# Two fused layers on eight cores: where GroupNorm's mean of squares, its scale and two high halves are computed

## The chip, the cores and the metric

The kernel runs on all 8 cores of one Trainium2 chip. Each core computes two of the sixteen images and talks to no other core. The metric is the device time of the slowest core in microseconds; the profile is that of the slowest core. TensorE, VectorE, ScalarE, GpSimd and SyncE are called PE, DVE, ACT, POOL and SP in the rows.

## The reference

```python
def _gn(v, G=32, eps=1e-5):            # 32 groups of 8 channels
    g = v.reshape(B_, G, C_ // G, H_, W_)
    m = jnp.mean(g, axis=(2, 3, 4), keepdims=True)
    s = jnp.var(g, axis=(2, 3, 4), keepdims=True)
    return ((g - m) / jnp.sqrt(s + eps)).reshape(v.shape)

# x: (16, 256, 64, 64) float32
x = x + _L0_conv_ref(_gn(x), ...)      # RMSNorm, 1x1 to qkv, linear attention, 1x1, RMSNorm
x = x + _L1_conv_ref(_gn(x), ...)      # 1x1 to 768 channels, depthwise 5x5, grouped 1x1,
                                       # relu linear attention, 1x1, BatchNorm
```

GroupNorm stands ahead of both layers. It needs, for each group of 8 channels, the mean and the variance over 8 x 4096 values; the normalised input then goes into 1x1 convolutions, that is, into matmuls over the 256 channels.

## The kernel before

An image lies as X, 128 partitions x KT=2 halves of the channels x N=4096 pixels, in NC=8 chunks of C=512 pixels. The code is written by hand, one instruction stream for each engine, with semaphores between them; within an engine the instructions run in the order of the code. Matmuls of the projections are done with f16 numbers split into a high half (the value rounded to f16) and a low half (the rest). XN[:, c, 0] is the high half of chunk c and XN[:, c, 1] its low half.

GroupNorm's statistics are computed four times, with a running number called count: 1 for layer 0 of image 0, 2 for layer 1 of image 0, 3 for layer 0 of image 1 (while layer 1 of image 0 finishes) and 4 for layer 1 of image 1. The steps are:

- stats (L1035): VectorE forms the moments of each chunk as soon as the chunk is there.
- moments (L1049 to L1058): VectorE aggregates them (L1054, L1055) into mean and variance of each channel (MV), copies the means into G4 (L1056), squares them (L1057) and adds the variance (L1058), so that G4 holds mean and mean of squares.
- gavg (L1400 to L1403): TensorE multiplies G4 by g8, a 128x128 matrix that averages groups of 8 channels, in f32, into PSUM bank 7.
- variance (L1060 to L1066): VectorE copies the averages out (L1064), squares the mean (L1065) and subtracts (L1066).
- rstd (L752 to L757): ScalarE forms the reciprocal root as exp(-0.5 ln(v + eps)) (L755, L757) in RS.
- affine_map (L1068 to L1073): VectorE multiplies RS by a constant (L1071; 1.0, or XS1 = 64 in counts 2 and 4) and forms NBI = -mean x RS (L1072).

Each small VectorE instruction waits for the one before it, by s_dchain.

Behind counts 2 and 4 the input of layer 1 is made. For chunks 0 and 1 ScalarE writes the high half straight from X (high1, L772, two instructions a chunk), and the f32 value is formed beside it in HB: by VectorE for chunks 0 and 2 (BY_DVE, L1383), by GpSimd for the others (affine, L604). For the other chunks ScalarE rounds HB into the high half (L781). low1 (L1116) on VectorE subtracts the high half from HB. HB and CT are one memory, so HB's rows are named CT. VectorE's order behind NBI is: chunk 0 of HB, low1(0), low1(1), chunk 2 of HB, low1(2), low1(3), and then its part of the projections.

project_first (L1545) is TensorE's first work of layer 1: block 1 for chunks 0 and 1 (16 matmuls on the high halves, 8 on the low), block 2 for chunks 2 and 3. It waits for s_hi1 (high halves) and s_lo1 (low halves). ScalarE's L871, VectorE's L1137 and TensorE's L1569 are the projections that follow. At the end of each half of the heads (PAIRS = 2) the part finish on VectorE and TensorE interleaves the last matmuls (L1499, L1678) with VectorE's L1101, L1106 and L1252; for count 3 moments runs just ahead of it and variance at its start.

Of the kernel before, what the change touches and what calls it, by code (L numbers as in the profile page):

```python
# [29 lines left out]
KT = CH // P  # L30
C = 512
NC = N // C
# [42 lines left out]
CI, CONE, CG8, CM8, CMGT, CTS, CSEL = (128 * j for j in range(7))  # L75
CROW = CSEL + 128
CSC = CROW + 32
E_RMS, E_DEN, E_GN, L_XS0, L_RMS, CNUM = range(6)


def constants():

    a = np.zeros((P, CSC + CNUM), np.float32)
    r = np.arange(P)
    a[:, CI:CI + P] = r[:, None] == r
    a[:, CONE:CONE + P] = 1.0
    a[:, CG8:CG8 + P] = (r[:, None] // 8 == r // 8) / 8.0
    place = 4 * (r // 32) + 2 * (r % 32 // 16) + r % 2
    a[:, CM8:CM8 + P] = place[:, None] == place

    head, row, chan = r // 32, r % RB, r % 64 // RB
    a[:, CMGT:CMGT + P] = (head[:, None] == head) & (row[:, None] == row)
    a[:, CTS:CTS + P] = chan[:, None] == chan
    for g in range(4):
        mine = (chan // D1 == g % 2)[:, None]
        a[:, CSEL + 32 * g:CSEL + 32 * g + 32] = mine & ((2 * chan + g // 2)[:, None] == np.arange(32))
    a[:, CROW:CROW + 32] = row[:, None] == np.arange(32) % RB
    a[:, CSC:] = [1e-12, 1e-15, 1e-5, math.log(XS0), math.log(CH ** 0.5)]
    return a


# [4 lines left out]
def two_layers(nc, x, cst, w0t, vecs, woutt, w1t, pwp, dwp, wpd, wpa, out):  # L106

    ctx = ExitStack()
    with ctx:
# [201 lines left out]
        s_yt = sem("s_yt")  # L311
        s_pad = sem("s_pad")
        s_hi1 = sem("s_hi1")
        s_lo1 = sem("s_lo1")
        s_h1 = sem("s_h1")
        s_h1v = sem("s_h1v")
# [420 lines left out]
        def _(act):  # L737
# [14 lines left out]
            def rstd(count):  # L752

                act.wait_ge(s_gvar, count)
                act.activation(RS[:, :], G4[:, 2, :], ACT.Ln, bias=const(E_GN)).then_inc(s_gln, 1)  # L755
                act.wait_ge(s_gln, count)
                act.activation(RS[:, :], RS[:, :], ACT.Exp, scale=-0.5).then_inc(s_grs, 1)  # L757

            def rms(buf, c, img, bank, ready, ln, inv, used, uses, shift):

# [6 lines left out]

            def high1(img, c):

                if c < 2:  # L770
                    for k in range(KT):
                        ins = act.activation(XN[:, c, 0, k, :], X[:, k, c * C:(c + 1) * C], ACT.Identity, scale=RS[:, k:k + 1],  # L772
                                             bias=NBI[:, k:k + 1])
                    ins.then_inc(s_hi1, 1)
                    return
                if c in BY_DVE:
                    act.wait_ge(s_h1v, KT * (img * len(BY_DVE) + BY_DVE.index(c) + 1))
                else:
# [172 lines left out]
        def _(dve):  # L951
# [89 lines left out]
                return X[:, k, c * C:(c + 1) * C]  # L1041


            LINKS = 7

            def step(ins, value):
                ins.then_inc(s_dchain, 1)
# [2 lines left out]
            def moments(count):  # L1050
# [2 lines left out]
                gate(dve, s_bn, count * KT * NC)  # L1053
                V.bn_aggr(MV[:, 0, :], ST[:, 0, :, :].rearrange("p a b -> p (a b)")).then_inc(s_dchain, 1)  # L1054
                step(V.bn_aggr(MV[:, 1, :], ST[:, 1, :, :].rearrange("p a b -> p (a b)")), done + 2)  # L1055
                step(V.tensor_copy(G4[:, 0, :], MV[:, :, 0]), done + 3)  # L1056
                step(V.tensor_tensor(G4[:, 1, :], MV[:, :, 0], MV[:, :, 0], ALU.mult), done + 4)  # L1057
                V.tensor_tensor(G4[:, 1, :], MV[:, :, 1], G4[:, 1, :], ALU.add).then_inc(s_gin, 1)  # L1058

            def variance(count):  # L1060

                done = (count - 1) * LINKS + 4
                dve.wait_ge(s_gavg, count)
                step(V.tensor_copy(G4[:, 0:2, :], PS[:, 7, 0:4].rearrange("p (a b) -> p a b", a=2)), done + 1)  # L1064
                step(V.tensor_tensor(G4[:, 2, :], G4[:, 0, :], G4[:, 0, :], ALU.mult), done + 2)  # L1065
                V.tensor_tensor(G4[:, 2, :], G4[:, 1, :], G4[:, 2, :], ALU.subtract).then_inc(s_gvar, 1)  # L1066

            def affine_map(count, scale):  # L1068

                dve.wait_ge(s_grs, count)  # L1070
                step(V.tensor_scalar(RS[:, :], RS[:, :], scale, None, ALU.mult), count * LINKS)  # L1071
                V.scalar_tensor_tensor(out=NBI[:, :], in0=G4[:, 0, :], scalar=-1.0, in1=RS[:, :], op0=ALU.mult,  # L1072
                                       op1=ALU.mult).then_inc(s_gn, 1)  # L1073

# [9 lines left out]
            moments(1)  # L1084
            across(0, 1, 1)
            variance(1)
            affine_map(1, 1.0)
            split_w0()
            vectors()
            weight_maxima()  # L1090
# [17 lines left out]

            def low1(img, c):

                dve.wait_ge(s_hi1, img * NC + c + 1)
                if c == 0:
                    dve.wait_ge(s_h1v, KT * (img * len(BY_DVE) + 1))
                if c == 1:
# [120 lines left out]
            def finish(img, pp, last):  # L1235
# [6 lines left out]
                for c in range(2, NC + 3):  # L1242
# [19 lines left out]
                    if 4 <= c + 1 < NC:  # L1262
                        normal(pp, c + 1)
                    if last and c == 3:
                        affine_map(img * 2 + 3, 1.0)

            def low0(img, c):

# [73 lines left out]
            for img in range(IMAGES):  # L1342
# [32 lines left out]

                moments(img * 2 + 2)
                variance(img * 2 + 2)
                affine_map(img * 2 + 2, XS1)
                dve.wait_ge(s_gn, img * 2 + 2)
                dve.wait_ge(s_x1, (img + 1) * NC)  # L1380
                for c in BY_DVE:
                    for k in range(KT):
                        V.tensor_scalar(HB[:, c % NH, k, :], X[:, k, c * C:(c + 1) * C], RS[:, k:k + 1], NBI[:, k:k + 1], ALU.mult,  # L1383
# [11 lines left out]
        def _(pe):  # L1395
# [4 lines left out]
            def gavg(count):  # L1400

                pe.wait_ge(s_gin, count)
                MM_(PS[:, 7, 0:4], g8, G4[:, 0:2, :].rearrange("p a b -> p (a b)"), start=True, stop=True).then_inc(s_gavg, 1)  # L1403

            def total(sums, img, c, bank, ready, signal, used, ring):

# [123 lines left out]
            def project_first(img):  # L1530
# [4 lines left out]
                for c in range(NC // 4):  # L1535
                    for b in range(2):
                        if b == 0:
                            pe.wait_ge(s_hi1, img * NC + 2 * c + 2)
                        else:
                            pe.wait_ge(s_lo1, img * NC + 2 * c + 2)  # L1540
                        for n in range(RB):
# [277 lines left out]
```

## Time and profile before

| | us |
|---|---|
| median of 3 runs | 904.98 (904.19 to 907.15) |
| the profiled execution | 905.59 |
| its span on the slowest core, core 7 | 903.3 |
| spans of the eight cores | 894.4 to 903.3 |
| TensorE matmuls busy | 761.5 (84%) |
| TensorE weight loads busy | 445.5 (49%) |
| VectorE busy | 675.1 (75%) |
| ScalarE busy | 467.5 (52%) |
| GpSimd busy | 277.0 (31%) |

Busy shares are averages over the whole span; TensorE's matmuls are pipelined and their ends are modelled. The chain of work that ended last is followed back from the last instruction to what released each step. A granted clock of 1.00 is 2.4 GHz, one of 0.50 is 1.2 GHz. Times in rows are counted from the start of the span.

### The profile page before, as it was taken

How to read it: one execution, taken by the hardware profiler on the slowest of the kernel's cores; microseconds unless marked ns; L12 is line 12 of the kernel's file. 1: busy time of each engine (PE TensorE's matmuls, PEld its weight loads, DVE VectorE, ACT ScalarE, POOL GpSimd, SP SyncE). 2: the span in 40 equal slices, each digit the busy share in tenths (PEclk: the TensorE clock that was granted, in tenths of full speed). 3: DMA queues.
4: the chain of work that ended last, by engine and by line, in shares of the span. 5: the costliest groups of instructions: out<-in, count | busy, mean ns of one | idle time of the engine just before them, and what ended most of it. 6: DMA issues, size and time to landing. Idle time of an engine off the chain costs nothing.

```text
span 903.3 us, 27131 instructions; the slowest of 8 cores (894.4 to 903.3 us)
## 1 busy us (share of the span) xinstructions
PE 761.5 (84%) x11810; PEld 445.5 (49%) x11810; DVE 675.1 (75%) x1080; ACT 467.5 (52%) x730; POOL 277.0 (31%) x303
## 2 busy tenths in 40 slices
PE   0588793998998999898788979589989899999986
PEld 0256442464545646444455754245644464655455
DVE  4899667767777756799686993876786785767776
ACT  0687593645347443133567846564443764422473
POOL 0769977300142000014237713680001500001420
PEclk9999796999999999999898997889999999999999
DMA  8142340026642022783137200002356200256516
GB/s 248 60 130 52 98 147 1 7 68 143 145 128 61 1 53 78 203 241 100 36 94 217 88 3 0 0 1 68 90 134 174 78 6 1 69 126 160 135 36 186
DMA packets 58181, 82.72 MB, mean 92 GB/s; under 512 B 6864, under 2 KB 35280, under 8 KB 57040
## 3 DMA queue, kind: packets, MB, share of 16 engines
q1 hardware_dynamic: 58064, 80.99, 33.5%
q8 instruction: 94, 1.54, 0.7%
q14 instruction: 23, 0.19, 0.1%
HBM read 31.06 MB, written 13.11 MB: 49 GB/s over the span
## 4 chain that ended last, share of the span: by engine, by line
PE 61%; DVE 22%; issue 7%; ACT 4%; DMA 2%; POOL 2%; SPq 1%; DVEq 0%; ACTq 0%; POOLq 0%
PE PS L1651 14%; PE PS L1569 12%; DVE CT L1127 6%; PE PS L1678 4%; PE PS L1516 4%; PE PS L1749 4%; PE PS L1499 3%; PE PS L1758 3%; PE PS L1483 2%; PE PS L1593 2%; PE PS L1442 2%; DVE ST L1035 2%; PE PS L1636 2%; PE PS L1526 2%; DMA XN<-in_x 1%
## 5 line engine op out<-in xcount | busy, mean ns | idle before, releaser
L1651 PE MATMUL PS<-CT,CW 64*32 64x512 f16 x5760 | 179.1, 380 | 19.4 <-issue 10.5
L703 POOL TENSOR_TENSOR OQ<-OQ,DN 128x512 f32<-128x512 f32 x24 | 32.5, 1354 | 416.9 <-ACT DN L904 416.9
L1127 DVE COPY CT<-CT 32x2176 f16<-32x2176 f16 x192 | 152.1, 792 | 8.7 <-DMA CT<-QKV 3.0
L1651 PEld LDWEIGHTS PS<-CT,CW 64*32 64x32 f16 x5760 | 80.7, 92 | 90.5 <-issue 35.6
L1569 PE MATMUL PS<-XN,W 128*128 128x512 f16 x528 | 115.3, 379 | 4.3 <-DVE QKV L1137 3.3
L1137 DVE SCALAR_TENSOR_TENSOR QKV<-PS,QKV 128x512 f16<-128x512 f32 x96 | 65.3, 690 | 48.7 <-ACT QKV L871 48.7
L871 ACT ACTIVATE QKV<-PS 128x512 f16<-128x512 f32 x96 | 56.9, 597 | 72.0 <-PE PS L1569 67.2
L1569 PEld LDWEIGHTS PS<-XN,W 128*128 128x128 f16 x528 | 51.0, 98 | 68.0 <-DVE QKV L1137 4.8
L1499 PE MATMUL PS<-QS_SPLIT,PD 128*128 128x512 f32 x192 | 56.9, 437 | 10.7 <-ACT QS_SPLIT L801 4.2
L897 ACT ACTIVATE KTb<-PS 128x512 f32<-128x512 f32 x32 | 19.1, 596 | 87.7 <-PE PS L1593 87.7
L597 POOL TENSOR_TENSOR CT<-QKV 128x512 f32<-128x512 f16 x32 | 41.3, 1306 | 64.9 <-DVE QS_SPLIT L1106 52.7
L1252 DVE SCALAR_TENSOR_TENSOR X<-PS,VEC,X 128x512 f32<-128x512 f32 x64 | 45.0, 744 | 11.5 <-PE PS L1678 11.5
L1442 PE MATMUL PS<-W,XN 128*128 128x128 f16 x768 | 47.6, 219 | 5.2 <-ACT VTb L728 5.2
L1442 PEld LDWEIGHTS PS<-W,XN 128*128 128x128 f16 x768 | 43.8, 98 | 14.1 <-ACT VTb L728 7.6
L1499 PEld LDWEIGHTS PS<-QS_SPLIT,PD 128*128 128x128 f32 x192 | 36.0, 193 | 29.1 <-issue 12.8
L1678 PE MATMUL PS<-QAH_SPLIT,PA 128*128 128x512 f32 x128 | 44.3, 428 | 6.5 <-DVE QAL_SPLIT L1241 6.5
L880 ACT ACTIVATE KTb<-PS,MX 124x512 f32<-124x512 f32 x36 | 24.7, 687 | 45.0 <-PE PS L1516 45.0
L1516 PE MATMUL PS<-I,QKV 128*124 128x128 f16 x576 | 40.1, 223 | 2.0 <-DVE QKV L1137 2.0
L1147 DVE TENSOR_SCALAR VTb<-PS,MX 124x512 f32<-124x512 f32 x36 | 27.0, 750 | 19.5 <-PE PS L1516 18.7
L644 POOL TENSOR_TENSOR QKV<-QKV 128x512 f32<-128x512 f32 x16 | 23.8, 1485 | 57.3 <-ACT QKV L832 56.3
L604 POOL TENSOR_SCALAR QKV<-XN,RS,NBI 128x512 f32<-128x512 f32 x32 | 38.8, 1219 | 0.0
L1516 PEld LDWEIGHTS PS<-I,QKV 128*124 128x124 f16 x576 | 35.6, 136 | 4.5 <-DVE QKV L1137 2.6
(180 smaller groups left out, 1505.0 us busy)
## 6 DMA issues: line engine op xcount, KB each, us to landing
CT<-QKV SPq DMA_DIRECT2D x192, 144.5 KB, 2.8
X<-in_x SPq DMA_DIRECT2D x4, 2048.0 KB, 12.2
QA<-OQ SPq DMA_DIRECT2D x64, 128.0 KB, 2.7
out_y<-X SPq DMA_DIRECT2D x16, 512.0 KB, 4.0
CW<-wc_split SPq DMA_DIRECT2D x48, 160.0 KB, 3.2
XN<-in_x SPq DMA_DIRECT2D x14, 512.0 KB, 5.7
WPA<-in_wpa SPq DMA_DIRECT2D x16, 128.0 KB, 3.2
wc_split<-CW SPq DMA_DIRECT2D x24, 80.0 KB, 1.8
```

Of the source, the lines that this page charges most:

```text
L597: pool.tensor_tensor(QF[:, c % QRING, :].rearrange("p (b w) -> p b w", w=W), padded(2, 0, HB8 * bh, HB8, t), padded(2, 1, HB8 * bh, HB8, t ...
L604: pool.tensor_scalar(buf[:, s, k, :], src(k, c), RS[:, k:k + 1], NBI[:, k:k + 1], ALU.mult, ALU.add).then_inc(signal, 1)
L871: act.activation(padded(ty, 0, HB8 * bh, HB8, t), PS[:, n % 4, :].rearrange("p (b w) -> p b w", w=W), ACT.Copy, scale=PROJ).then_inc(s_phi, 1)
L1127: V.tensor_copy(CT[to:to + 32, m, :, h, 0:NB * WP], CT[low:low + 32, m, :, h, WP:(NB + 1) * WP]).then_inc(s_cth, 1)
L1137: V.scalar_tensor_tensor(out=padded(ty, 1, HB8 * bh, HB8, t), in0=PS[:, n % 4, :].rearrange("p (b w) -> p b w", w=W), scalar=PROJ, in1=pad ...
L1252: V.scalar_tensor_tensor(out=xs, in0=PS[:, OBANK[d % 3] + k, :].rearrange("p (b w) -> p b w", w=W), scalar=VEC[:, 7, k:k + 1], in1=xs, op0 ...
L1442: last = MM_(PS[:, bank, j * P:(j + 1) * P], XN[:, d, b, k, j * P:(j + 1) * P], W0[:, a, k, o:o + HID], start=(i == 0), stop=(i == 3 * KT ...
L1499: last = MM_(PS[:, OBANK[d % 3] + k, :], PD[:, a, k * P:(k + 1) * P], QNS[:, b, d % 2, :], start=((a, b) == SPLIT[0]), stop=False)
L1516: last = MM_(PS[0:TP, DBANK[u % 2] + ty, j * P:(j + 1) * P], stretch(ty, a, 4 * u + j), I16[:, :], start=(a == 0), stop=(a == 1))
L1569: last = MM_(PS[:, n % 4, :].rearrange("p (c b w) -> p c b w", c=NC // 2, w=W), W1[:, a, k, ty, :], half_rows(b, k, bh, t), start=(i == 0) ...
L1651: last = MM_(PS[32 * g:32 * g + 32, 2 * m + R, :].rearrange("p (b w) -> p b w", w=W), CW[64 * R:64 * R + 64, n % CWR, g % 2, a, dx, :], mv ...
L1678: last = MM_(PS[:, OBANK[e % 3] + k, :], PA[:, a, k * P:(k + 1) * P], (QAH, QAL)[b][:, e % 2, :], start=False, stop=((a, b) == SPLIT[-1]))
```

## The change

It does four things.

- moments no longer forms the mean of squares. VectorE only squares the means; gavg averages the means, and adds up in PSUM the averages of the variances and of the squared means, with three f32 matmuls behind one wait. variance then copies only the mean out and subtracts from PSUM directly.
- The factor XS1 goes as a bias log(XS1) into rstd's exponential for even counts; affine_map loses its multiplication (L1071). LINKS, the number of chained steps of a count, goes from 7 to 4.
- The high half of chunk 1 is written by VectorE, ahead of chunk 0 of HB; ScalarE writes only that of chunk 0 and goes on to chunk 2.
- A semaphore s_hiv counts VectorE's two instructions; low1(1) and TensorE's block 1 wait for it, and the counts of s_hi1 are shifted by one an image.

```diff
-E_RMS, E_DEN, E_GN, L_XS0, L_RMS, CNUM = range(6)
+E_RMS, E_DEN, E_GN, L_XS0, L_RMS, L_XS1, CNUM = range(7)
-    a[:, CSC:] = [1e-12, 1e-15, 1e-5, math.log(XS0), math.log(CH ** 0.5)]
+    a[:, CSC:] = [1e-12, 1e-15, 1e-5, math.log(XS0), math.log(CH ** 0.5), math.log(XS1)]
@@ rstd
-                act.activation(RS[:, :], RS[:, :], ACT.Exp, scale=-0.5).then_inc(s_grs, 1)
+                if count % 2 == 1:
+                    act.activation(RS[:, :], RS[:, :], ACT.Exp, scale=-0.5).then_inc(s_grs, 1)
+                else:
+                    act.activation(RS[:, :], RS[:, :], ACT.Exp, scale=-0.5, bias=const(L_XS1)).then_inc(s_grs, 1)
@@ high1
-                if c < 2:
+                if c == 1:
+                    return
+                if c == 0:
                     for k in range(KT):
@@ moments
-                step(V.tensor_copy(G4[:, 0, :], MV[:, :, 0]), done + 3)
-                step(V.tensor_tensor(G4[:, 1, :], MV[:, :, 0], MV[:, :, 0], ALU.mult), done + 4)
-                V.tensor_tensor(G4[:, 1, :], MV[:, :, 1], G4[:, 1, :], ALU.add).then_inc(s_gin, 1)
+                V.tensor_tensor(G4[:, 1, :], MV[:, :, 0], MV[:, :, 0], ALU.mult).then_inc(s_gin, 1)
@@ variance
-                step(V.tensor_copy(G4[:, 0:2, :], PS[:, 7, 0:4].rearrange("p (a b) -> p a b", a=2)), done + 1)
+                step(V.tensor_copy(G4[:, 0, :], PS[:, 7, 0:KT]), done + 1)
                 step(V.tensor_tensor(G4[:, 2, :], G4[:, 0, :], G4[:, 0, :], ALU.mult), done + 2)
-                V.tensor_tensor(G4[:, 2, :], G4[:, 1, :], G4[:, 2, :], ALU.subtract).then_inc(s_gvar, 1)
+                V.tensor_tensor(G4[:, 2, :], PS[:, 7, KT:2 * KT], G4[:, 2, :], ALU.subtract).then_inc(s_gvar, 1)
@@ affine_map
-                step(V.tensor_scalar(RS[:, :], RS[:, :], scale, None, ALU.mult), count * LINKS)
@@ low1
-                dve.wait_ge(s_hi1, img * NC + c + 1)
+                if c == 1:
+                    dve.wait_ge(s_hiv, KT * (img + 1))
+                else:
+                    dve.wait_ge(s_hi1, img * (NC - 1) + max(c, 1))
@@ VectorE, behind affine_map(img * 2 + 2)
+                for k in range(KT):
+                    V.tensor_scalar(XN[:, 1, 0, k, :], of_x(k, 1), RS[:, k:k + 1], NBI[:, k:k + 1], ALU.mult,
+                                    ALU.add).then_inc(s_hiv, 1)
                 for c in BY_DVE:
@@ gavg
-                MM_(PS[:, 7, 0:4], g8, G4[:, 0:2, :].rearrange("p a b -> p (a b)"), start=True, stop=True).then_inc(s_gavg, 1)
+                MM_(PS[:, 7, 0:KT], g8, MV[:, :, 0], start=True, stop=True)
+                MM_(PS[:, 7, KT:2 * KT], g8, MV[:, :, 1], start=True, stop=False)
+                MM_(PS[:, 7, KT:2 * KT], g8, G4[:, 1, :], start=False, stop=True).then_inc(s_gavg, 1)
@@ project_first
-                            pe.wait_ge(s_hi1, img * NC + 2 * c + 2)
+                            pe.wait_ge(s_hi1, img * (NC - 1) + 2 * c + 1)
+                            if c == 0:
+                                pe.wait_ge(s_hiv, KT * (img + 1))
```

## Rows read from the trace of the kernel before

**Rows 1.** The page: the chain that ended last, share of the span by engine.

```profile
PE 61%; DVE 22%; issue 7%; ACT 4%; DMA 2%; POOL 2%; SPq 1%; DVEq 0%; ACTq 0%; POOLq 0%
```

**Rows 2.** Chain of waits, 130 to 200 us: start us, us, what.

```profile
145.22 0.18 DVE G L1056
...
145.62 0.17 DVE G L1058
...
145.83 0.60 PE PS L1403 x2
...
147.61 0.18 DVE RS L1071
...
147.81 0.17 DVE NBI L1072
...
148.19 3.09 POOL CT L604 x2
...
154.31 2.01 ACT XN L781 x2
...
156.37 2.15 PE PS L1545 x18
```

**Rows 3.** Chain of waits, 570 to 640 us: blocks 1 and 2 of image 1.

```profile
589.91 5.28 PE PS L1545 x24
...
595.19 2.43 PE PS L1545 x18
```

**Rows 4.** Weight loads: two of a timeline (start us, us), then one line's min/median/max ns.

```profile
24.44 0.50 PEld L1403 LDWEIGHTS PS<-G,CO 128*128 128x128 f32 x2 [0.76 <-DVE G L1058]
24.96 0.50 PEld L1713 LDWEIGHTS PS<-SK,CO 1*128 1x128 f32 x2
...
L1612 PEld LDWEIGHTS PS<-KS,CO x32: 186/188/189, 227.2 to 862.2; 128*128 128x128 f32 x32
```

**Rows 5.** Groups of ScalarE by line: busy us, mean ns | idle before.

```profile
L724 ACT ACTIVATE KFC<-KNB 128x1 f32<-128x1 f32 x14 | 4.0, 282 | 0.0
...
L757 ACT ACTIVATE RS<-RS 128x2 f32<-128x2 f32 x4 | 0.8, 203 | 0.1
```

**Rows 6.** Timeline around count 3, 440.8 to 444 us.

```profile
441.83 0.69 DVE L1101 TENSOR_TENSOR CT<-CT,PS 128x512 f32<-128x512 f32 x1
...
441.95 0.36 PE L1403 MATMUL PS<-G,CO 128*128 128x4 f32 x2 [0.61 <-DVE G L1058]
...
443.82 0.15 DVE L1064 COPY G<-PS 128x4 f32<-128x4 f32 x1
```

**Rows 7.** Timeline of VectorE, then single instructions of GpSimd, then one line of VectorE.

```profile
148.01 1.00 DVE L1383 TENSOR_SCALAR CT<-X,RS,NBI 128x512 f32<-128x512 f32 x2
149.56 1.24 DVE L1116 TENSOR_TENSOR XN<-CT,XN 128x1024 f16<-128x1024 f32 x1 [0.55 <-ACT XN L772]
151.38 1.22 DVE L1116 TENSOR_TENSOR XN<-CT,XN 128x1024 f16<-128x1024 f32 x1 [0.58 <-POOL CT L604]
152.52 1.75 DVE L1383 TENSOR_SCALAR CT<-X,RS,NBI 128x512 f32<-128x512 f32 x2
...
148.19 1.30 POOL L604 TENSOR_SCALAR CT<-X,RS,NBI 128x512 f32<-128x512 f32 x1 [5.14 <-DVE NBI L1072]
149.47 1.80 POOL L604 TENSOR_SCALAR CT<-X,RS,NBI 128x512 f32<-128x512 f32 x1
159.16 0.76 POOL L604 TENSOR_SCALAR CT<-X,RS,NBI 128x512 f32<-128x512 f32 x1
...
L992 DVE TENSOR_SCALAR W<-X,WSC x1: 620/620/620, 27.5 to 27.5; 128x768 f16<-128x768 f32 x1
```

**Rows 8.** Stretches: us, busy us of PE, PEld, DVE, ACT, POOL; then PEclk.

```profile
142.00:146.00 4.00, 0.17 (x1) 0.17 (x2) 3.50 (x9) 0.00 (x0) 1.05 (x1) 0.50 0.00 0
...
155.00:156.00 1.00, 0.99 (x7) 0.52 (x5) 0.60 (x1) 1.00 (x2) 1.00 (x2) 0.76 0.00 0
159.00:160.00 1.00, 0.24 (x3) 0.08 (x2) 0.69 (x1) 1.00 (x3) 1.00 (x3) 1.00 0.00 0
```

More of the change, by code:

```diff
@@ L313, in two_layers @@
         s_hi1 = sem("s_hi1")
+        s_hiv = sem("s_hiv")
         s_lo1 = sem("s_lo1")
@@ L1041, in of_x @@
                 return X[:, k, c * C:(c + 1) * C]
-            LINKS = 7
+            LINKS = 4
             def step(ins, value):
@@ L1055, in moments, with affine_map @@
                 step(V.bn_aggr(MV[:, 1, :], ST[:, 1, :, :].rearrange("p a b -> p (a b)")), done + 2)
-                step(V.tensor_copy(G4[:, 0, :], MV[:, :, 0]), done + 3)
-                step(V.tensor_tensor(G4[:, 1, :], MV[:, :, 0], MV[:, :, 0], ALU.mult), done + 4)
-                V.tensor_tensor(G4[:, 1, :], MV[:, :, 1], G4[:, 1, :], ALU.add).then_inc(s_gin, 1)
+                V.tensor_tensor(G4[:, 1, :], MV[:, :, 0], MV[:, :, 0], ALU.mult).then_inc(s_gin, 1)
             def variance(count):
-                done = (count - 1) * LINKS + 4
+                done = (count - 1) * LINKS + 2
                 dve.wait_ge(s_gavg, count)
-                step(V.tensor_copy(G4[:, 0:2, :], PS[:, 7, 0:4].rearrange("p (a b) -> p a b", a=2)), done + 1)
+                step(V.tensor_copy(G4[:, 0, :], PS[:, 7, 0:KT]), done + 1)
                 step(V.tensor_tensor(G4[:, 2, :], G4[:, 0, :], G4[:, 0, :], ALU.mult), done + 2)
-                V.tensor_tensor(G4[:, 2, :], G4[:, 1, :], G4[:, 2, :], ALU.subtract).then_inc(s_gvar, 1)
-            def affine_map(count, scale):
+                V.tensor_tensor(G4[:, 2, :], PS[:, 7, KT:2 * KT], G4[:, 2, :], ALU.subtract).then_inc(s_gvar, 1)
+            def affine_map(count):
                 dve.wait_ge(s_grs, count)
-                step(V.tensor_scalar(RS[:, :], RS[:, :], scale, None, ALU.mult), count * LINKS)
                 V.scalar_tensor_tensor(out=NBI[:, :], in0=G4[:, 0, :], scalar=-1.0, in1=RS[:, :], op0=ALU.mult,
@@ L1086, in _ @@
             variance(1)
-            affine_map(1, 1.0)
+            affine_map(1)
             split_w0()
@@ L1264, in finish @@
                     if last and c == 3:
-                        affine_map(img * 2 + 3, 1.0)
+                        affine_map(img * 2 + 3)
             def low0(img, c):
@@ L1377, in _ @@
                 variance(img * 2 + 2)
-                affine_map(img * 2 + 2, XS1)
+                affine_map(img * 2 + 2)
                 dve.wait_ge(s_gn, img * 2 + 2)
                 dve.wait_ge(s_x1, (img + 1) * NC)
+                for k in range(KT):
+                    V.tensor_scalar(XN[:, 1, 0, k, :], of_x(k, 1), RS[:, k:k + 1], NBI[:, k:k + 1], ALU.mult,
+                                    ALU.add).then_inc(s_hiv, 1)
                 for c in BY_DVE:
```

## The prediction, blind

> **What bounds the kernel now.** I read four views in this order. The page first: most of the chain that ended last is matmuls, with VectorE second [rows 1]. The busy shares hide something that decides this case: each of the two images passes through short stretches in which TensorE stands still and everything hangs on a string of tiny instructions. So the second view is the chain of waits around such a stretch, the GroupNorm ahead of layer 1 of image 0 (145.2 to 148.0 us), and the stretch behind it up to the first projections [rows 2]. The reader is to see two things there. From the last aggregation to NBI there is one instruction at a time: three on VectorE, the group average on TensorE, three on VectorE, two on ScalarE, two on VectorE, about 0.20 us from start to start. Behind NBI the chain does not go through the ScalarE instructions that write the high halves of chunks 0 and 1; it goes through GpSimd (chunk 1 into HB), low1(1), the two VectorE instructions that form chunk 2 [rows 7], ScalarE's high halves of chunks 2 and 3, and only then TensorE's second block. Image 1 repeats both parts 438.8 us later (block 2 at 595.19 against 156.37); there block 1 runs right up to block 2 [rows 3], so it and ScalarE's chunk 3 are late together.
>
> The same statistics chain occurs four times: count 1 (layer 0, image 0), 2 (layer 1, image 0), 3 (layer 0, image 1, computed while layer 1 of image 0 finishes) and 4 (layer 1, image 1). In all four some of it is on the path, so instructions of 0.2 us count in full. The third view is the timeline of single instructions (prices and collisions), the fourth the table of short windows with the granted clock.
>
> **The change, part by part.**
>
> *Moments.* Of the three small VectorE instructions after the aggregation two go (the copy of the means and the sum). They start 0.20 us apart [rows 2]: -0.40 us in each of the four counts.
>
> *Group average.* One f32 matmul becomes three that follow one another, all behind the same wait. An f32 matmul here is two weight loads and two matmuls. One took 0.60 us on the chain [rows 2]; where another f32 one stood right behind it the start came 0.52 us later (24.44 to 24.96), each pair of loads taking 0.50 us [rows 4]. Two more cost 2 x 0.52 = +1.04 us where TensorE is at the lower level of its clock, as it is ahead of counts 2 and 4, where it had next to nothing to do (granted 0.50, so 1.2 GHz) [rows 8]. Loads later in the kernel took 188 ns [rows 4], which gives 2 x 2 x 0.19 + gaps, some 0.8 us; that is the lower end. The pair at 24.44 is count 1 itself, with loads of 0.25 us, so I take 1.04 there too.
>
> *Variance.* A copy, a square and a difference before and after; the difference now reads PSUM. The copy that reads PSUM now takes as long as its neighbours [rows 2], so nothing.
>
> *Scale in the exponential.* The multiplication L1071 goes from all four: its start and the next are 0.20 us apart [rows 2], -0.20 us. In counts 2 and 4 the exponential gets a bias operand. A one-column exponential with one took 282 ns, the one here without took 203 ns [rows 5]: +0.08 us. The bracket is 0 to 0.09.
>
> Statistics in sum: count 1: -0.40 + 1.04 - 0.20 = +0.44. Counts 2 and 4: -0.40 + 1.04 - 0.20 + 0.08 = +0.52 each. Count 3 is another case. There TensorE had finished the average at 442.31, but VectorE, which in its own order first does L1101 and L1106 (it waits for ScalarE between them), reads it at 443.82 [rows 6]. That cover is 1.5 us; both ends move 0.4 us forward, and the two added matmuls use 0.8 to 1.0 of it. So the matmuls are hidden there, and the 0.40 us taken out of VectorE ahead of L1101 is a gain, since L1101 starts right behind the last of them [rows 6] and the chain goes through it. The multiplication saved later, in finish, lies beside matmuls and gives nothing. If the cover were gone count 3 would be +0.4. So: -0.40. The four together: 0.44 + 0.52 - 0.40 + 0.52 = +1.08 us.
>
> *High halves.* ScalarE loses two of its four instructions: the first two are ready at 149.56 [rows 7], all four where block 1 starts (589.91 in image 1, that is 151.09 in image 0) [rows 3]. So block 1 can start 1.5 us earlier. That gains nothing by itself: block 2 waits for ScalarE's chunks 2 and 3, which wait for VectorE's chunk 2 [rows 2]. What is late next is unchanged, and it is the engine that gets the added work: VectorE now writes the high half of chunk 1 (two instructions) before chunk 0 of HB, low1(0), low1(1) and chunk 2. Queued behind the two are all of these, and ScalarE and TensorE wait for the last. An instruction of this kind started 0.50 us after the one before in the first pair; one with f16 output and 768 columns took 0.62 us [rows 7], so f16 output is not dearer. Added: 1.0 us. Cover: VectorE stood idle 0.55 us ahead of low1(0) and 0.58 us ahead of low1(1) [rows 7]. On VectorE alone 1.13 us of holes would swallow 1.0 us of work. But the second hole ends with GpSimd's chunk 1, and GpSimd isn't independent: one of its instructions takes 0.76 us when VectorE doesn't disturb it, 1.30 us where the first VectorE pair ran, 1.80 us where low1(0) ran; in return VectorE's second pair, with GpSimd in full run, took 1.75 us instead of 1.00 [rows 7]. Between these two engines the work goes one after the other.
>
> So I lay out the new order from NBI's end (t = 0). ScalarE's chunk 0 is ready at 1.5. VectorE's first pair ends at 1.0, as before. The lower end: the second pair is as fast, 2.0, low1(0) ends at 3.2, and GpSimd, held by four of these instead of two and then by low1(0), ends chunk 1 at about 3.7 instead of 3.27: low1(1) starts 0.4 us later than the 3.37 of before. If GpSimd slipped its two instructions in without ever delaying VectorE, low1(1) could start at 3.2, which is a gain of 0.15; nothing reaches below that, as VectorE alone needs that long. The upper end: the second pair is as slow as the 1.75 us one (2.75), low1(0) waits for another GpSimd instruction (0.5) and ends at 4.5, low1(1) and chunk 2 follow: 1.1 us later. I take 0.7 us, between them and nearer the slow pair, since GpSimd is in full run by then. Twice, once an image: +1.4 us.
>
> On that collision the Trainium skill, SBUF — State Buffer, section "Who interferes with whom", says that a VectorE instruction in a 2-port mode or with two SBUF inputs and a GpSimd instruction exclude one another for the whole of the instruction. The durations of [rows 7] agree in direction (1.30 and 1.80 us against 0.76 us). By it alone two added instructions of 0.50 us would put 1.0 us ahead of low1(1), 2.0 us for both images in place of 1.4.
>
> Sum: 1.08 + 1.4 = +2.5 us. Everything behind these points hangs on them, so I let it through to the end undiminished. The profiled execution took 905.59 us (span 903.3) and would become 908.1; it is 0.6 us above the median of the runs shown, 904.98, which becomes **907.5 us**.
>
> **Rivals.**
> *A, the holes swallow the pair.* GpSimd gets through between VectorE's instructions, low1(1) starts within 0.2 us of before. For it: 1.13 us of holes. Against: 1.30 and 1.80 us on GpSimd [rows 7]. Statistics alone remain, +1.1, with -0.3 to +0.4 for both images: 905.7 to 906.6, about 906.1.
> *B, the clock.* TensorE's first block starts 1.5 us earlier, pauses for low1(1), ends 1.5 us earlier, and block 2 starts later: a hole of over 2 us, which was 0.4 us. Before, the grant rose at about 155.5 [rows 8], after 4.4 us of unbroken matmuls. If the broken work doesn't raise it before block 2, the 24 matmuls of that block take 0.22 us (5.28 / 24) [rows 3] instead of 0.12 (2.15 / 18) [rows 2], 2.4 us more an image: 909.9 for one image, 912.3 for both. Against: from 159 to 160 us TensorE was busy 24% and kept the upper level [rows 8].
> *C, faster.* On a core where the grant rises only behind the start of block 2, the earlier block 1 pulls the rise ahead of it, by up to 1.5 us, and half of that is saved: 0.75 us an image. With A and with the two added matmuls at 0.8 us in three counts instead of 1.04 (-0.7) that is 904.98 + 1.1 - 0.7 - 1.5 - 0.3 = 903.6. To be faster by over 0.3% (2.7 us) it needs another 1.3 us; this mechanism decides only from a rise of the clock that is earlier by some 4 us. Slight.
> *D, it doesn't do what it says.* If the two added matmuls overlapped their loads with what is there (0.1 us each instead of 0.52), the average would cost +0.2 instead of +1.04 in three counts: the statistics would be -0.4, -0.32, -0.40 and -0.32, together -1.44, the sum 0.0 and the time 905.0. Against: loads back to back at 0.25 us each [rows 4].
>
> **How the numbers follow.** Forecast 0.60; A 0.15; B 0.13; C 0.05; D 0.07. The forecast has its own range, 1.08 + 2 x (0.4 to 1.1) and 0.5 either way for the runs: 906.4 to 908.9 around 907.5. For 8 in 10 I take in A, D and B for one image: 904.3 to 910.8. About 0.3% (2.7 us, so below 902.3 or above 907.7) is what a measurement of this kernel can tell from no change. Slower: not quite half of the forecast (0.28) and B (0.13): 0.41. Faster: 0.06, the tail of C and D. Same: 0.53.
>
> **What would show it.** The chain from the first instruction behind the aggregation to NBI's end at counts 2 and 4: 2.76 us before (145.22 to 147.98), 3.3 after. Six weight loads of 0.25 us in a row at the average. At count 3 VectorE's L1101 0.4 us closer behind the aggregation. Behind NBI: VectorE's four multiplications, GpSimd's first two instructions over 3.4 us together, ScalarE's chunk 2 starting 6.7 to 7.4 us after NBI's end instead of 6.3, TensorE's block 1 starting at 1.5 to 1.6 instead of 3.05 and idle over 1.5 us ahead of block 2. The forecast is wrong if VectorE's chunk 2 is not later (A), if block 2's matmuls take 0.22 us (B), or if the three matmuls take under 1 us (D).

## The result and the profile after

The kernel after took 916.55 us (median of 6 runs, 913.61 to 951.62), the kernel before 905.33 us (6 runs, 904.19 to 966.95). The ratio is 1.0123, with a 95% interval of 1.0081 to 1.0165: slower by 7 to 15 us. The undisturbed medians are 914.7 us after and 905.0 us before. (Some runs of every kernel were slower because the granted clock of one die was held lower; the ratios leave out most of these, and every median called undisturbed, and every mean over fewer than eight cores, leaves out all of them.) The profiled execution took 914.04 us; its slowest core is now core 0.

The page of the kernel after, its head, its engines, the chain and the queue that loads code:

```profile
span 911.9 us, 27152 instructions; the slowest of 8 cores (904.3 to 911.9 us)
PE 767.7 (84%) x11826; PEld 450.0 (49%) x11826; DVE 675.8 (74%) x1072; ACT 465.1 (51%) x726; POOL 273.5 (30%) x303
...
q8 instruction: 94, 1.54, 0.7%
...
PE 61%; DVE 22%; issue 8%; ACT 5%; DMA 2%; SPq 1%; DVEq 0%; ACTq 0%
```

Shares as in [rows 1]; all eight cores are later, 904.3 to 911.9 us against 894.4 to 903.3. Nothing on this page says where 10 us went. Cutting both traces at the same instructions does. Each line is the mean over the eight cores of the time between two named instructions, in us. A "convolution stretch" runs from the start of ScalarE's last L880 of a half of the heads (the source's line numbers are those of before) to the start of its last L921; it is filled with the matmuls of the 5x5 convolution (L1651).

| stretch | before | after | difference |
|---|---|---|---|
| start to NBI of count 2 | 148.14 | 148.95 | +0.81 |
| NBI 2 to the end of ScalarE's chunk 3 (image 0) | 8.34 | 9.34 | +1.00 |
| from there to the first L871 | 2.31 | 3.25 | +0.94 |
| convolution, image 0, first half | 67.77 | 68.22 | +0.45 |
| convolution, image 0, second half | 74.36 | 74.75 | +0.39 |
| from there to NBI of count 4 | 151.21 | 151.79 | +0.58 |
| NBI 4 to the end of ScalarE's chunk 3 (image 1) | 8.34 | 9.34 | +1.00 |
| from there to the first L871 | 2.40 | 3.46 | +1.06 |
| convolution, image 1, first half | 67.88 | 69.22 | +1.34 |
| convolution, image 1, second half | 67.39 | 69.00 | +1.62 |
| all other stretches | | | +0.46 |
| span | 898.66 | 908.31 | +9.65 |

Three parts of about 2.0 us (chunk 3), 2.0 us (from chunk 3 to L871) and 3.8 us (convolution), and less than 2 us for everything else. Two executions of the kernel before differ by up to 0.6 us in one of these stretches, and kernels whose edit doesn't touch a stretch by up to 2 us in the two that end at an NBI and up to 1.4 us in the convolution of image 0 (below). The convolution isn't touched by the diff.

The chain of waits of the kernel after, core 0, 143 to 162 us (start us, us, what), which answers to [rows 2] and [rows 7]:

```profile
145.71 0.17 DVE G L1062
...
145.93 0.59 PE PS L1412 x2
146.51 0.43 PE PS L1413 x2
146.94 0.44 PE PS L1414 x2
...
148.32 0.30 ACT RS L761
...
148.65 0.17 DVE NBI L1075
...
148.84 1.00 DVE XN L1388 x2
149.85 1.68 DVE CT L1392 x2
...
153.15 1.21 DVE XN L1122
154.36 1.77 DVE CT L1392 x2
...
156.15 2.01 ACT XN L787 x2
...
158.21 3.81 PE PS L1558 x17
```

Two VectorE instructions are gone ahead of the average and one ahead of NBI. The average has three steps, the added ones 0.43 and 0.44 us. From the end of the aggregation to the end of NBI it is 3.13 us in counts 2 and 4 on every core, where it was 2.79, and 3.04 in count 1. Behind NBI, GpSimd has left the chain; VectorE fills it, with one pair at 1.00 us and the next at 1.7. ScalarE's chunk 2 starts 7.3 us after NBI's end (6.3 before). And block 2 takes 0.22 us a matmul (3.81 / 17), where [rows 2] shows 0.12.

The table of stretches of the same core (us, busy us of PE, PEld, DVE, ACT, POOL, then PEclk), which answers to [rows 8], shows why:

```profile
150.00:151.00 1.00, 0.39 (x3) 0.29 (x4) 1.00 (x2) 0.36 (x1) 1.00 (x2) 0.50 0.00 0
153.00:154.00 1.00, 1.00 (x6) 0.50 (x4) 1.00 (x2) 0.00 (x0) 1.00 (x1) 0.62 0.00 0
154.00:156.00 2.00, 1.09 (x9) 0.70 (x8) 2.00 (x3) 0.00 (x0) 2.00 (x3) 1.00 0.00 0
156.00:158.00 2.00, 0.00 (x0) 0.00 (x0) 0.88 (x2) 1.85 (x2) 2.00 (x3) 0.80 0.00 0
158.00:160.00 2.00, 1.79 (x9) 1.31 (x10) 1.71 (x2) 0.15 (x1) 2.00 (x1) 0.50 0.00 0
160.00:162.00 2.00, 2.00 (x11) 1.41 (x10) 0.00 (x0) 0.00 (x0) 2.00 (x4) 0.50 0.00 0
```

The grant rises from 1.2 to 2.4 GHz while block 1 runs (0.62 in the second row, 1.00 in the third); then TensorE stands still, the grant falls in that hole (0.80), and block 2 runs at 1.2 GHz (0.50). Over eight cores and two images, the grant fell again in 13 of 16 passages: in 7 it fell inside a hole of 2.7 us, in 6 about a microsecond into block 2, behind a hole of 1.9 to 2.1 us. In the kernel before it fell in none of 16.

At count 3 the timeline of the kernel after (core 0), against [rows 6]:

```profile
445.93 0.31 DVE L1061 BATCH_NORM_AGGREGATE MV<-ST 128x2 f32<-128x48 f32 x1
...
446.28 0.16 DVE L1062 TENSOR_TENSOR G<-MV 128x2 f32<-128x2 f32 x1
446.47 0.69 DVE L1104 TENSOR_TENSOR CT<-CT,PS 128x512 f32<-128x512 f32 x1
...
447.02 0.36 PE L1414 MATMUL PS<-G,CO 128*128 128x2 f32 x2
...
448.46 0.15 DVE L1068 COPY G<-PS 128x2 f32<-128x2 f32 x1
```

The third matmul is done at 447.38, a microsecond before VectorE reads it. L1104 (L1101 before) starts 0.23 us behind the aggregation's end on every core, where it was 0.63:

```profile
440.89 0.32 DVE L1055 BATCH_NORM_AGGREGATE MV<-ST 128x2 f32<-128x48 f32 x1
```

### The profile page after: what moved, and what is told of

Read it like the earlier page. It is cut to its first block, busy times and chain, and to the rows that moved or that the text cites. A ratio compares the mean times of both kernels' runs of the same rounds, so it can differ in the third digit from the quotient of the medians.

```text
span 911.9 us, 27152 instructions; the slowest of 8 cores (904.3 to 911.9 us)
## 1 busy us (share of the span) xinstructions
PE 767.7 (84%) x11826; PEld 450.0 (49%) x11826; DVE 675.8 (74%) x1072; ACT 465.1 (51%) x726; POOL 273.5 (30%) x303
## 3 DMA queue, kind: packets, MB, share of 16 engines
q8 instruction: 94, 1.54, 0.7%
## 4 chain that ended last, share of the span: by engine, by line
PE 61%; DVE 22%; issue 8%; ACT 5%; DMA 2%; SPq 1%; DVEq 0%; ACTq 0%
PE PS L1664 15%; PE PS L1582 12%; DVE CT L1133 5%; PE PS L1691 5%; PE PS L1527 4%; PE PS L1762 4%; PE PS L1510 3%; PE PS L1606 3%; PE PS L1771 3%; PE PS L1494 2%; PE PS L1649 2%; DVE ST L1041 2%; PE PS L1537 2%; PE PS L1453 2%; DMA XN<-in_x 1%
## 5 line engine op out<-in xcount | busy, mean ns | idle before, releaser
L1133 DVE COPY CT<-CT 32x2176 f16<-32x2176 f16 x192 | 150.2, 782 | 8.2 <-DMA CT<-QKV 2.4
## 6 DMA issues: line engine op xcount, KB each, us to landing
X<-in_x SPq DMA_DIRECT2D x4, 2048.0 KB, 10.6
```

Of the source, the lines that this page charges most:

```text
L1133: V.tensor_copy(CT[to:to + 32, m, :, h, 0:NB * WP], CT[low:low + 32, m, :, h, WP:(NB + 1) * WP]).then_inc(s_cth, 1)
```

## The experiments

My theory after the comparison had three parts: a collision of VectorE and GpSimd behind NBI, the clock lost in the hole ahead of block 2, and, for the convolution, the borders at which TensorE's code is loaded. The page counts 94 loads on q8, 1.54 MB, so 16 KB each. The Trainium skill, Advanced Engine Details and Errata, section "ISA Cache", counts 256 instructions to 16 KB, which makes 128 pairs of weight load and matmul. The rival to the last part was that the convolution is only longer because of what came before it.

**The change without the high halves.**

```diff
 # kernel after
-                if c == 1:
-                    return
-                if c == 0:
+                if c < 2:
...
-                for k in range(KT):
-                    V.tensor_scalar(XN[:, 1, 0, k, :], of_x(k, 1), ...).then_inc(s_hiv, 1)
```

> The change without the high halves: three matmuls in the average, the shorter chains, the scale in the exponential; chunk 1's high half stays with ScalarE. Theory 1 (the loss is in the high halves and in nothing else): +0.8 us, and the convolution stretches (matmuls of the 5x5 convolution, four of them) take as long as before. Theory 2 (TensorE's code is loaded in blocks, and 16 matmuls more in its stream move each block's border by 8 to 16 matmuls, so that the stops at the borders no longer fall into waits that are there anyway): the convolution stretches are longer by what they are after the whole change, about 0.4, 0.4, 1.3 and 1.6 us, and the kernel is 4 to 5 us slower than before. The time from NBI to block 2 is 8.4 us in both, as before.

Ratio to before 1.0058 (1.0005 to 1.011). Block 2 as before (chunk 3 ends at 8.34 us, L871 2.2 us later), the convolution stretches 68.16, 74.53, 69.27 and 68.63 us: image 1 has nearly all of its loss. Theory 1, which puts all into the high halves, falls by these stretches (its +0.8 us alone lies just inside the interval). The stretch up to the NBI of count 4 is 1.4 us longer than before, which neither theory had.

**The high halves alone.**

```diff
 # kernel before
+                for k in range(KT):
+                    V.tensor_scalar(XN[:, 1, 0, k, :], of_x(k, 1), ...).then_inc(s_hiv, 1)
                 for c in BY_DVE:
 # and the waits and high1 of the kernel after
```

> The kernel before with the high half of chunk 1 moved to VectorE and nothing else. Theory 1: all of the loss, +10 us. Theory 2: VectorE's chunk 2 is 1.0 us later and block 2, which runs at the lower clock because the clock falls in the hole ahead of it, costs another 1.0 us on average, each twice: +4 us, and the convolution stretches stay as before within 0.2 us each (TensorE's stream is longer by two waits only).

Ratio 1.0057 (1.0009 to 1.0106). Chunk 3 ends at 9.34 us in both images on every core. From there to L871 2.63 us in image 0 and 3.42 in image 1; the grant fell again in 9 of 16 passages. Convolution 67.93, 74.93, 67.86 and 67.11 us: as before but for the second, 0.57 us longer, where 0.2 was allowed. Each half of the change costs about half of the loss. Of the 5.6 us that this one adds to the mean core, 2.0 are the collision and 1.3 the clock; another 2.1 stand in the stretch from image 0's last convolution to the NBI of count 4, which the edit doesn't touch, and weren't traced to a cause (the whole change adds 0.6 there).

**Sixteen tiny matmuls at the start.**

```diff
 # kernel before; GpSimd clears W1[:, 0, 0, 0, :] first
+            pe.wait_ge(s_padm, 1)
+            for _ in range(16):
+                MM_(PS[:, 7, 8:12], W1[:, 0, 0, 0, :], W1[:, 0, 0, 0, 0:4], start=True, stop=True)
             pe.wait_ge(s_loadc, 16)
             turn_maxima(0, 1, 1)
```

> The kernel before with 16 tiny f16 matmuls (4 columns) at the very start of TensorE's stream, where it waits for the input anyway. Nothing on the path is touched. Theory 2 (borders of code blocks): the convolution stretches of image 1 are longer by about 1.3 and 1.6 us as after the change (a shift by 16 there too), those of image 0 by 0.2 to 1 us; the kernel 3 to 4 us slower. Rival (the convolution stretches are longer because the GroupNorm chain ahead moved them against the DMAs or the clock): no difference, within 0.5 us.

Ratio 1.0093 (1.0055 to 1.0132); the undisturbed medians are 910.7 and 905.7 us, so some 5 us, for work that lies in TensorE's idle time at the start and takes 0.6 us there (1.00 to 1.59 us). Convolution on cores 2 to 5: 68.62, 75.77, 69.12 and 68.15 us. The first of image 1 is the same 69.1 to 69.3 as in the two kernels above that also shift TensorE's code by 16 matmuls there. The rival, that the GroupNorm chain moved the convolution, falls: here that chain is the one of before. Nor is it the chip: the high halves alone, traced on the same chip, took 67.86 and 67.11 us in image 1. The loss is larger than the 3 to 4 us expected; image 0 lost 0.9 and 1.4 us.

**A full load of code, on the kernel before.** The same with `range(128)`.

> The kernel before with 128 tiny matmuls at the start of TensorE's stream: 256 instructions, one load of code. Theory 2: the borders fall where they did, so the convolution stretches are those of before within 0.3 us each, and the kernel is no slower than 1 us, although eight times as many instructions were added as in the run with 16, which lost 8 us. Rival (added instructions cost by their number): slower by 3 us and more in the convolution stretches.

Four runs only, too few for a ratio; the fastest took 904.13 us, where the fastest of before took 904.25 and the fastest with sixteen matmuls 909.24. Convolution (six cores) 67.66, 76.10, 67.38 and 67.03: image 1 is back (0.5 and 0.4 us below before, both beyond the 0.3 I gave), the second half of image 0 is 1.7 us longer. That stretch varies most from execution to execution (74.36 and 74.85 in two of the kernel before, 75.8 in two of the lean kernel), so I read nothing from it. For image 1, not the number of instructions costs, but the remainder.

**The kernel after, moved to a full load.** The same pad with `range(112)` on the kernel after; with the change's own instructions that makes 256.

> The kernel after with 112 more tiny f16 matmuls at the start of TensorE's stream (where it waits for the input). With the change's own 16 matmuls and few waits TensorE's stream in layer 1 of image 1 is then longer by 256 instructions, 16 KB, which is what one load of its code moves. Theory 2 (borders of code blocks): the convolution stretches of image 1 return to those of before within 0.3 us each (from +1.35 and +1.63), and the whole is some 3 us faster than the kernel after. Rival (it is the number of instructions in the stream as such, or the time of the GroupNorm chain): they stay at +1.3 and +1.6 or grow.

Ratio to before 1.0023 (0.9972 to 1.0074), where the kernel after had 1.0123. The undisturbed medians say 909.9 against 905.0 us: of 9.7 us, 4.9 are left, near the 4.3 us of collision and clock. Convolution 67.05, 74.73, 67.46 and 66.90 us, in sum 276.1 against 281.2 after and 277.4 before. 112 matmuls without use take back all of the convolution's loss, in image 1 by 0.4 and 0.5 us more than all, a little beyond the 0.3 I gave. Chunk 3 is at 9.34 and the clock falls as before it, so the high halves' loss is still in.

The stops can be seen. Weight loads of TensorE, a timeline of the kernel after on core 0, and one of the kernel with sixteen matmuls on core 4, at the same place in the work (start us, us, what, idle before):

```profile
839.90 0.12 PEld L1624 LDWEIGHTS PS<-CO,KVM 128*32 128x32 f32 x2
840.87 0.14 PEld L1624 LDWEIGHTS PS<-CO,KVM 128*32 128x32 f32 x4 [0.86 <-issue]
```

```profile
832.37 0.14 PEld L1613 LDWEIGHTS PS<-CO,KVM 128*32 128x32 f32 x5 [0.44 <-issue]
833.08 0.14 PEld L1613 LDWEIGHTS PS<-CO,KVM 128*32 128x32 f32 x3 [0.57 <-issue]
```

In the middle of eight small weight loads that wait for nothing that the profile shows, TensorE stops for 0.86 and 0.57 us. In the kernel before that group runs through, eight in one row:

```profile
827.18 0.16 PEld L1611 LDWEIGHTS PS<-CO,KVM 128*32 128x32 f32 x8 [0.43 <-issue]
827.38 0.30 PEld L1612 LDWEIGHTS PS<-KS,CO 128*128 128x128 f32 x2
827.69 0.12 PEld L1651 LDWEIGHTS PS<-CT,CW 64*32 64x32 f16 x10
828.10 0.57 PEld L1651 LDWEIGHTS PS<-CT,CW 64*32 64x32 f16 x32 [0.29 <-issue]
```

Counted from TensorE's first weight load, the stop lies at number 11030 in the kernel after and in the kernel before (there it is the short one of 0.29 us at 828.10), at 11031 with sixteen added, while the work at that number differs by 16. A stop of 1.4 to 2.0 us stands at number 10524 in all three on every core, and at 10652, 128 later, in both kernels moved by a full load. At 10524 on core 0 before and core 0 after, then at 10652 on core 4 of the kernel after with 112 added:

```profile
809.77 0.57 PEld L1651 LDWEIGHTS PS<-CT,CW 64*32 64x32 f16 x30 [1.70 <-issue]
```

```profile
821.84 1.00 PEld L1664 LDWEIGHTS PS<-CT,CW 64*32 64x32 f16 x46 [1.76 <-issue]
```

```profile
819.07 0.57 PEld L1666 LDWEIGHTS PS<-CT,CW 64*32 64x32 f16 x30 [1.42 <-issue]
```

The Trainium skill, Advanced Engine Details and Errata, section "ISA Cache", gives a cache line of 16 KB or 256 instructions. By that rule the borders recur every 128 pairs of weight load and matmul and move with the number of instructions ahead; the traces agree (10524 and 10652, 16 KB a load; from 10524 to 11030 it is 506 pairs, a little under four times 128, where TensorE's waits and other instructions lie between the pairs).

The trace also holds the loads themselves, the packets of q8. The stops at 10524, 11030 and 11409 were read on all eight cores of the kernel before, of the one after and of the one with sixteen matmuls: each of the 72 ends 1.2 to 1.6 us behind the end of a 16 KB packet, and 2.2 to 3.0 us behind its start, while packets come some 4 us apart. So TensorE is waiting for its code there. Over the eight cores the three stops grew from 1.62, 0.23 and 0.56 us before to 2.00, 0.71 and 0.82 after, together 1.1 of the 1.6 us that this stretch lost.

**The hole filled.**

```diff
 # kernel after
+                            if c == 1:
+                                for _ in range(9):
+                                    MM_(PS[:, 7, 0:256], W1[:, 0, 0, 0, :], XN[:, 0, 0, 0, 0:256], start=True, stop=True)
                             pe.wait_ge(s_hi1, img * (NC - 1) + 2 * c + 1)
```

> The kernel after with nine matmuls without use (256 columns, f16, into a free bank) in the hole ahead of block 2, once an image. Clock theory (the granted clock rises after block 1 and is taken back because the hole is empty, so block 2 runs at 1.2 GHz): with the hole filled the clock stays up once it has risen, and from NBI's end to the first ScalarE instruction of the projections it takes 11.5 to 11.8 us on every core, where it is 11.6 to 14 us after the change and 10.6 to 10.8 before; 1.1 us an image less than after the change. Rival (block 2 is late for another reason): no core gains. The convolution stretches move with the 9 or 18 added matmuls and are not to be compared.

The first L871 starts 11.56 to 11.58 us after NBI in all 16 passages, where it was 11.6 to 13.5 after the change and 10.6 to 10.9 before; the grant fell in none. The table of stretches of core 1, where the grant rose early:

```profile
155.00:157.00 2.00, 1.73 (x13) 1.10 (x12) 2.00 (x3) 0.00 (x0) 2.00 (x2) 0.83 0.00 0
157.00:159.00 2.00, 1.17 (x11) 0.80 (x9) 0.88 (x2) 1.13 (x2) 2.00 (x3) 1.00 0.00 0
159.00:161.00 2.00, 1.07 (x10) 0.97 (x11) 2.00 (x2) 0.88 (x1) 2.00 (x2) 1.00 0.00 0
```

The nine matmuls don't close the hole, they shorten it: where the grant rose early it is 1.8 us instead of 2.7. The clock part is shown. The whole kernel stays at 1.0079 (1.0018 to 1.014): its code is moved again, by 9 matmuls in image 0 and 18 in image 1, and its convolution in image 0 is 0.9 us longer than before in both halves. That this comes of the moved code isn't shown; the lean kernel below is as long there with its code unmoved.

**VectorE's pair alone, and the early start alone.** The first adds the two instructions to the kernel before and takes nothing from ScalarE; the second leaves chunk 1's high half out.

```diff
 # dve_pair: kernel before
+                for k in range(KT):
+                    V.tensor_scalar(XN[:, NC - 1, 0, k, :], of_x(k, 1), RS[:, k:k + 1], NBI[:, k:k + 1], ALU.mult, ALU.add)
 # early_only: high_only without VectorE's pair and without the waits on it
```

> The kernel before with VectorE's added pair and nothing moved away from ScalarE: the two instructions go into the high half of chunk 7, which is written again later. TensorE's block 1 starts as before. Collision theory (VectorE and GpSimd cannot both use the memory here, so the holes on VectorE's row swallow nothing): from NBI's end to the end of ScalarE's chunk 3 9.3 us instead of 8.3 in both images, as after the change. Rival (the holes swallow the pair, and what delayed chunk 2 after the change was its wait on the new semaphore or the start of TensorE): 8.3 to 8.5 us. Clock: block 1 starts 1.3 us later than after the change, so the hole ahead of block 2 is 0.9 to 1.4 us instead of 1.9 to 2.7, and on most cores the clock does not fall: first ScalarE instruction of the projections at 11.6 us.

Chunk 3 ends at 9.34 us in all 16 passages, the grant never falls, L871 starts at 11.57 us. VectorE's timeline on core 0:

```profile
150.10 1.00 DVE L1383 TENSOR_SCALAR XN<-X,RS,NBI 128x512 f16<-128x512 f32 x2
151.02 1.75 DVE L1387 TENSOR_SCALAR CT<-X,RS,NBI 128x512 f32<-128x512 f32 x2
152.88 2.73 DVE L1117 TENSOR_TENSOR XN<-CT,XN 128x1024 f16<-128x1024 f32 x2
155.53 1.83 DVE L1387 TENSOR_SCALAR CT<-X,RS,NBI 128x512 f32<-128x512 f32 x2
```

The holes of [rows 7] are gone; chunk 0's pair now takes 1.75 us instead of 1.00, and low1(0) with low1(1) 2.73 us where two took 2.46.

> The kernel before with chunk 1's high half left out: ScalarE doesn't write it, nor does VectorE (left out: these two instructions; chunk 1's projections are computed from old values). So block 1 starts 1.3 us earlier and VectorE has nothing added. Collision theory: ScalarE's chunk 3 ends at 8.3 us as before. Clock theory: the hole ahead of block 2 is 1.7 us and more instead of 0 to 0.4, and on those cores on which the clock rises at 5 to 6 us it falls again at 8.5 to 9.5 us, during block 2; there the first projection comes at 11 to 12 us instead of 10.6; on the others at 10.6. Rival (an earlier start of TensorE is never worse): 10.6 us on every core.

Chunk 3 ends at 8.34 us in all passages. The grant rose early and fell again in 7 of 16; there L871 starts at 11.9 to 12.2 us, in the other nine at 10.57. Core 7 is one of the seven (two stretches of its table):

```profile
155.00:156.00 1.00, 0.00 (x0) 0.00 (x0) 0.07 (x1) 1.00 (x2) 1.00 (x2) 1.00 0.00 0
156.00:158.00 2.00, 1.10 (x6) 0.78 (x7) 2.00 (x2) 0.84 (x1) 2.00 (x2) 0.56 0.00 0
```

So an earlier start of TensorE, with no engine burdened by it, costs some 1.5 us where the clock falls, and where it doesn't it gains at most the 0.3 us by which the kernel before was late on some cores (10.6 to 10.9). In seven of the nine the hole was 1.4 us, shorter than the 1.7 I expected. Both kernels were executed once, so they have no ratio; their sixteen passages each split the loss of an image: 1.0 us for the collision, the rest for the clock.

**The kernel before, once more.**

> The kernel before once more, for a trace from the same chip as the others of this row: stretches as in the first trace within 0.3 us, the waits on other cores' memory traffic excepted. Every theory expects no difference.

Convolution 67.95, 74.85, 67.83 and 66.84 us, and 148.7 us up to the first NBI of layer 1 where it was 148.1: two executions of one kernel differ by up to 0.55 us in such a stretch, more than the 0.3 I gave.

**A lean version.** Scale in the exponential, the mean of squares formed in place, one matmul.

```diff
 # kernel before, with the scale in the exponential as in the kernel after
-                step(V.tensor_copy(G4[:, 0, :], MV[:, :, 0]), done + 3)
-                step(V.tensor_tensor(G4[:, 1, :], MV[:, :, 0], MV[:, :, 0], ALU.mult), done + 4)
-                V.tensor_tensor(G4[:, 1, :], MV[:, :, 1], G4[:, 1, :], ALU.add).then_inc(s_gin, 1)
+                step(V.tensor_tensor(G4[:, 1, :], MV[:, :, 0], MV[:, :, 0], ALU.mult), done + 3)
+                V.tensor_tensor(MV[:, :, 1], MV[:, :, 1], G4[:, 1, :], ALU.add).then_inc(s_gin, 1)
...
-                MM_(PS[:, 7, 0:4], g8, G4[:, 0:2, :]...)
+                MM_(PS[:, 7, 0:4], g8, MV[:, :, :].rearrange("p b a -> p (b a)"), start=True, stop=True)
```

> The kernel before with the scale in the exponential, and a mean of squares formed in place in the aggregate by VectorE (one copy less), so that one matmul still averages both. TensorE's stream has exactly the instructions of before. The chains lose 0.2 us (copy) and 0.2 us (multiplication) each, counts 2 and 4 get 0.08 us back: -0.4, -0.32, -0.2 and -0.32, together -1.2 us, if the small prices of the prediction hold. Convolution stretches as before within 0.3 us. Theory 1 says the same, so this run tests the prices and not the theories.

Ratio 0.9961 (0.9895 to 1.0027), open; so the same kernel again, with more runs:

> The lean kernel once more, since its interval was wide and its trace came from a disturbed run: 1.2 us less in the chains; the stretches from the start to the first NBI and on to the second together 0.7 us shorter than before, convolution stretches within 0.4 us. Ratio 0.9985, which five rounds can hardly tell from one. A ratio over 1.003 would speak against the small prices of the prediction.

0.9989 (0.9972 to 1.0007), where 0.9985 was expected: too small to tell from none. In the trace the saving is there, in the chain of waits from 138 to 152 us:

```profile
145.60 0.17 DVE G L1059
...
145.79 0.17 DVE MV L1060
...
146.01 0.60 PE PS L1404 x2
...
147.55 0.31 ACT RS L760
...
147.88 0.17 DVE NBI L1073
```

From 145.60 to 148.05 it is 2.45 us, 2.76 before [rows 2]: -0.31, and -0.32 was worked out.

The other expectations of this run failed. The time up to the first NBI of layer 1 is 0.3 us longer than before and not shorter, from image 0's last convolution to the NBI of count 4 it is 1.5 us longer, and the convolution takes 68.71, 75.76, 68.09 and 67.41 us, in image 0 0.9 and 1.4 us longer, with TensorE's stream as it was. This run and the traces of VectorE's pair alone and of the early start alone come from a chip on which the kernel before took 910.8 us (undisturbed median), where it took 905.0 to 905.7 on the others, and no trace of the kernel before was taken there. So a difference of 1 to 2 us in those stretches between traces of different chips says nothing of an edit; the convolution of image 1, at 67.76 to 68.11 and 67.20 to 67.41 us in these three, stays near before.

**The lean version with half a load of code.** The pad with `range(64)`.

> The lean kernel with 64 tiny matmuls at the start of TensorE's stream: 128 instructions, half of a load of code. If the borders of the loads matter and not the number of instructions, the convolution stretches differ from those of before, with either sign (0.3 us or more in at least two of the four), and are not half of anything: 16 matmuls gave +1.3 and +0.9 to +1.5 us in image 1, 128 gave -0.4 and +0.4. Rival (by number, small): all four as before within 0.3 us.

Ratio 0.9959 (0.9936 to 0.9982), faster than before and the best kernel of this study. Against the trace of before from another chip its convolution stretches differ by +0.3, -0.9, 0.0 and -0.3 us (68.23, 73.93, 67.83, 66.49); only the second is beyond what executions differ by, and it is the one that varies most. So the expectation, two stretches at least, isn't met against that trace. The lean kernel's own trace is from the same chip and differs by the pad alone, and against it all four are shorter, by 0.5, 1.8, 0.3 and 0.9 us, and the mean core by 4.4. That points to the convolution, and so to the place of the code, for the 3 to 4 us; with one execution of each it isn't proved.

## Why the prediction was wrong

- *Moments, scale.* Right. Three VectorE instructions are gone, at 0.20 us each; the exponential with a bias takes 0.30 us on the chain instead of 0.21.
- *Group average.* Right in kind, a term too large: two f32 matmuls more cost 0.43 + 0.44 = 0.87 us and not 1.04. So counts 2 and 4 cost +0.34 each (0.52 forecast), count 1 +0.25 (0.44). The 0.52 was read from an average and another f32 matmul behind it.
- *Count 3.* Right where it can be read: L1101 0.40 us earlier, the three matmuls hidden. That these 0.40 us reach the end isn't shown; the stretch that holds them grew by 0.57 us. The statistics in all +0.53 us instead of +1.08, if they do.
- *High halves, the collision.* Right in mechanism, mis-sized: 1.00 us an image instead of 0.7, +2.0 us in place of 1.4. VectorE's second pair came at the slow price, near the upper end. The exclusion that the Trainium skill states for the two engines (SBUF — State Buffer, "Who interferes with whom") gave just this 2.0. With the statistics that makes 2.5 us, the sum of the forecast: luck, as one term was 0.5 us too high and the other 0.6 too low.
- *"That gains nothing by itself."* True, and too little. The forecast let block 2 run at 0.12 us a matmul. Rival B had the price (0.22 us) and the hole, with a chance of 0.13, but not the mechanism: the clock doesn't fail to rise, it rises and is taken back in the hole or just behind it. It happened in 13 of 16 passages and costs 2.0 us on the mean core, for both images. What was held against B, that TensorE kept the upper level at 24% busy, was read from a stretch without a hole of this length. Block 1 itself started 1.81 us after NBI, not 1.5 to 1.6.
- *The step that failed.* "Everything behind these points hangs on them, so I let it through to the end undiminished." I took every stretch behind NBI as a block that is moved and keeps its length. The convolution stretches grew by 3.8 us, the largest part of the loss, and no rival had that: each added matmul was priced where it stands, and not by what it does to the 11,000 behind it. Experiments with 16, 112 and 128 matmuls without use show it for image 1, whose two stretches make 3.0 of the 3.8 us; the 0.8 us of image 0 is hardly more than the 0.7 us by which a second execution of the kernel before differs there.

Chains 0.5, collision 2.0, clock 2.0 and convolution 3.8 make 8.3 of the 9.65 us of the mean core. The remaining 1.3 us, most of it in layer 0 of both images, wasn't traced to a cause; that code borders moved there too is possible and wasn't tested. Why a border stops TensorE for 0.2 us in one place and for 2.0 in another is answered in part: the stop ends when the code is there, so its length is what is left of the 2.2 to 3.0 us from the start of the load when TensorE runs out of work. What sets the start of a load wasn't tested.

## What to carry to other kernels

In a long unrolled program an instruction has a second price, its place: where TensorE runs without a pause, compare the stops at equal instruction numbers before an edit is blamed, compare traces from one chip, and try a pad at an idle place before an edit is given up. A hole in one engine's row is no cover for work that another engine's memory access has to share. And starting TensorE earlier is worth something only if it can go on; an early start followed by a hole loses the clock and costs more than it saves.

## What I had not expected of the hardware

- Loads of TensorE's code, 16 KB each, stop it for 0.2 to 2.0 us inside dense stretches, at fixed instruction numbers, until 1.2 to 1.6 us after the packet. Sixteen added matmuls of 4 columns cost 0.9% (0.5 to 1.3%), by the undisturbed medians 5 us of 905.7.
- The granted clock fell in a hole of 1.9 to 2.7 us between two blocks of matmuls, or just behind it, after it had risen in the first of them, and stayed when nine matmuls had shortened the hole to 1.8 us or less.
- A VectorE pair of 1.00 us, put into a row with 1.13 us of holes, cost the full 1.00 us in 16 of 16 passages.
